# Image 0's row maxima from float32 products without stacks, the ramp written out per engine, and the second pair's inverse transform on GpSimd

**Profile.** How to read it: one execution, slowest core, us unless ns; L and a number is a source line. 1 busy time by engine, 2 the same in 40 slices (tenths; PEclk the granted TensorE clock), 3 DMA queues, 4 the chain that set the end, 5 groups by cost and what they waited for, 6 DMA issues and landing times.

```text
span 154.5 us, 2578 instructions; the slowest of 8 cores (152.4 to 154.5 us)
## 1 busy us (share of the span) xinstructions
PE 119.1 (77%) x872; PEld 83.5 (54%) x872; DVE 114.5 (74%) x308; ACT 65.3 (42%) x140; POOL 37.4 (24%) x50
## 2 busy tenths in 40 slices
PE   0001099978947874989999898999899799899891
PEld 0001088666834543756766475556566365667780
DVE  1687899988994985489767789958995642278893
ACT  3000050015223021085768767657663866732260
POOL 7002900239614014022502600000251026021000
PEclk9999999999987785599999999999999999999999
DMA  4999302301793797502296655115000000000007
GB/s 130 218 273 318 121 0 45 91 0 35 165 254 82 220 252 185 173 24 82 78 172 167 163 151 165 45 54 152 1 4 2 0 4 4 0 0 2 2 5 271
DMA packets 13394, 15.86 MB, mean 103 GB/s; under 512 B 2116, under 2 KB 10436, under 8 KB 13252
## 3 DMA queue, kind: packets, MB, share of 16 engines
q1 hardware_dynamic: 12580, 15.01, 36.1%
q10 hardware_dynamic: 800, 0.68, 1.8%
HBM read 10.34 MB, written 4.19 MB: 94 GB/s over the span
## 4 chain that ended last, share of the span: by engine, by line
PE 51%; DVE 24%; DMA 11%; ACT 5%; issue 5%; POOL 1%; ACTq 1%; SPq 1%; DVEq 0%; POOLq 0%
PE ps_o L1042 9%; PE ps_s L1027 8%; PE ps_m L1014 7%; DMA gw<-gate_w 6%; DVE negm L810 6%; PE ps_a L979 5%; DMA ks<-parts_scratch 4%; PE ps_b L986 4%; PE ps_m L1139 3%; DVE prob L661 3%; PE ps_a L972 3%; PE ps_b L979 2%; DVE xn L785 2%; ACT parts L505 2%; PE ps_a L995 2%
## 5 line engine op out<-in xcount | busy, mean ns | idle before, releaser
L810 DVE TENSOR_REDUCE negm<-ps_m 128x2 f32<-128x512 f32 x64 | 41.4, 682 | 15.9 <-PE ps_m L1014 15.8
L573 ACT ACTIVATE prob<-ps_s 128x512 f32<-128x512 f32 x64 | 36.7, 600 | 18.5 <-PE ps_s L1027 18.1
L1014 PE MATMUL ps_m<-ks,qs 96*128 96x256 bf16 x128 | 25.3, 287 | 1.5 <-DVE negm L810 1.2
L1027 PE MATMUL ps_s<-qs,ks 98*128 98x256 bf16 x128 | 24.0, 274 | 1.5 <-ACT prob L573 1.4
L1064 PE MATMUL ps_s<-w_attn,ident 128*128 128x256 f32 x52 | 16.0, 464 | 4.8 <-DVE gate L691 4.4
L1042 PE MATMUL ps_o<-prob,vaug 128*32 128x256 f32 x256 | 17.1, 385 | 0.0
L1027 PEld LDWEIGHTS ps_s<-qs,ks 98*128 98x128 bf16 x128 | 10.5, 97 | 10.6 <-ACT prob L573 6.4
L1014 PEld LDWEIGHTS ps_m<-ks,qs 96*128 96x128 bf16 x128 | 12.4, 103 | 6.5 <-DVE negm L810 3.1
L1064 PEld LDWEIGHTS ps_s<-w_attn,ident 128*128 128x128 f32 x52 | 11.8, 237 | 7.4 <-issue 4.9
L448 POOL TENSOR_TENSOR parts<-res,parts 128x512 bf16<-128x512 f32 x7 | 8.4, 1202 | 24.1 <-ACT parts L505 24.1
L1060 PE MATMUL ps_o<-gpart,blk 128*128 128x10 f32 x4 | 1.0, 315 | 14.6 <-DVE gpart L661 14.6
(11 more groups left out here) (139 smaller groups left out, 200.2 us busy)
## 6 DMA issues: line engine op xcount, KB each, us to landing
parts_scratch<-parts SPq DMA_DIRECT2D x8, 256.0 KB, 3.1
qs<-parts_scratch SPq DMA_DIRECT2D x16, 128.0 KB, 3.1
ks<-parts_scratch SPq DMA_DIRECT2D x14, 128.0 KB, 2.8
gw<-gate_w SPq DMA_DIRECT2D x1, 1152.0 KB, 9.9
img<-x SPq DMA_DIRECT2D x2, 512.0 KB, 7.7
parts_scratch<-parts SPq DMA_DIRECT2D x8, 128.0 KB, 2.5
qs<-parts_scratch SPq DMA_DIRECT2D x16, 64.0 KB, 2.7
out<-prob SPq DMA_DIRECT2D x4, 256.0 KB, 2.1
```

The lines of the kernel that those rows point to most:

```text
L573: act.activation(flat(prob[:, h % 8]), ps_s[h % 2][:], ACT.Exp, scale=SCALE).then_inc(exp_ok, 1)
L810: dve.tensor_reduce(negm[:, i % 2, half, c, 2 * j:2 * j + 2], scores, AX.X, ALU.max, negate=True).then_inc(max_ok, 1)
L1014: last = pe.matmul(ps_m[g % 3][:, j * T:(j + 1) * T], qs[i % 2][0:KS, 2 * pair + j, c * P:(c + 1) * P], ks[i % 2][0:KS, 2 * pair + j], sta ...
L1027: last = pe.matmul(ps_s[h % 2][:, c * T:(c + 1) * T], ks[i % 2][0:KM, h, c * P:(c + 1) * P], qs[i % 2][0:KM, h], start=True, stop=True)
```

**Old kernel.**

| what | value |
|---|---|
| time, median of 3 | 156.07 us (155.83 to 156.41) |
| profiled execution | 156.25 us, its slowest core's span 154.5 us |
| TensorE busy | 119.1 us (77%) |
| VectorE busy | 114.5 us (74%) |
| ScalarE busy | 65.3 us (42%) |
| GpSimd busy | 37.4 us (24%) |
| 66 to 86 us: TensorE, VectorE, ScalarE busy | 19.20, 16.35, 15.26 us |
| granted TensorE clock at 31.5 to 48.5, 48.5 to 60, 60 to 66 us | 0.90, 0.79, 0.54 |

**Task.**

```python
h = tok(x)                                  # Haar, gates, inverse Haar
x1 = layernorm(h)                           # rows of 256
k = q_like(x1 @ Wk); q = q_like(x1 @ Wq)    # 16 heads of 16
v = k                                       # values are the keys
attn = softmax((q * s) @ (k * s).T)         # s = 256 ** -0.25
h = h + (attn @ v) @ Wo + bo
x2 = layernorm(h); beta = mean(|W|); w_q = clip(round(W / beta), -1, 1)
xn = layernorm(x2) * g + b; gamma = max(|xn|)   # over tokens
h = h + (clip(xn * 128 / gamma) @ w_q) * gamma * beta / 128
```

**Patch.** Image 0 is projected with weights in their plain order (`first_w`), so that a head's 16 rows lie together. Keys (`kx`) and queries (`qx`, once with the even heads' rows kept and once with the odd heads', by the 0/1 columns `parity`) are copied as float32, and image 0's maxima come from float32 products over 32 rows. Its stacks are still made for the scores; their writes now put the heads in order and are 12 DMAs instead of 4. The ramp is one function on each engine in place of slots -4 to -1. The second pair's forward transform goes from GpSimd to VectorE (level 0), its scaling to ScalarE and its whole inverse to GpSimd; image 2's variance, transposes and projection go into slot 0, and the values of image 2 into slot 1.

```diff
+        parity = sb("parity", [P, 2])
+        kx = sb("kx", [P, EC, T])
+        qx = sb("qx", [P, EC, 2, T])
...
-                self.xT, self.f0, self.rest0 = {-1: (11, 13, 15), 0: (6, 8, 11)}.get(s, (0, 3, 5))
-
-                self.f1 = {-1: {}, 0: {3: 2, 12: 3}}.get(s, {7: s + 3} if -3 <= s < -1 else {})
-                self.keys = {-2: 12, 0: 13}.get(s, 7)
-                self.first_maxima = {-1: 8}.get(s, 9)
+                early = s == 0
+                self.xT = {2: 2, 7: 3} if early else {}
+                self.f0 = {3: 2, 9: 3} if early else {}
+                self.f1 = {5: 2, 12: 3} if early else {}
+                self.rest0 = {h + 2: i for h, i in self.f0.items()}
+                self.rest1 = {h + 2: i for h, i in self.f1.items()}
+                self.keys = {1: {3: 2, 7: 3}}.get(s, {})
+                self.first_maxima = 9
...
+            def first_high_to_dram(f):
+                to = parts_dram[0, f].rearrange("a (d h) t -> a h d t", h=HC)
+                sp.wait_ge(high_ok, f + 1)
+                for a in (2, 3):
+                    sp.dma_start(to[a], parts[:, 0, f, a]).then_inc(high_out[0][f], 16)
+                sp.wait_ge(mid_ok, f + 1)
+                for a in (1, 4):
+                    sp.dma_start(to[a], parts[:, 0, f, a]).then_inc(high_out[0][f], 16)
...
+            def ramp():
+                tokens_in(0)
+                first_high_to_dram(0)
+                first_low_to_dram(0)
+                first_high_to_dram(1)
+                stacks_in(0, 0)
+                first_low_to_dram(1)
+                high_to_dram(1, 0)
+                low_to_dram(1, 0)
+                stacks_in(1, 0)
+                high_to_dram(1, 1)
+                low_to_dram(1, 1)
+                stacks_in(0, 1)
+                tokens_in(1)
+                stacks_in(1, 1)
+                for f in range(EC):
+                    high_to_dram(2, f)
+                    low_to_dram(2, f)
...
+            def ramp():
+                for i in range(GI):
+                    rstd(i)
+                for i in range(GI):
+                    for f in range(EC):
+                        low_part(i, f)
+                for l in reversed(range(LEVELS)):
+                    pool.wait_ge(scaled, 2 * LEVELS - 1 - l)
+                    back_rows(pool, seq, 1, l)
+                    last = back_columns(pool, 1, l)
+                    if l:
+                        seq.link(last)
+                last.then_inc(rec_ok, 1)
+                pool.wait_ge(ffn_w_in, 32)
+                for i in range(GI):
+                    add_bias(i)
+                for i in range(GI, NI):
+                    rstd(i)
...
+            def early_queries(f, ps):
+                act.wait_ge(early_dve, f + 1)
+                copy(qx[:, f, 0], ps[:, T:2 * T], parity[:, 0:1]).then_inc(early_act, 1)
...
+            def early(f, ps):
+                dve.tensor_copy(kx[:, f], ps[:, 0:T])
+                dve.tensor_scalar(qx[:, f, 1], ps[:, T:2 * T], parity[:, 1:2], None, ALU.mult).then_inc(early_dve, 1)
...
+                dve.wait_ge(x_in[1], 16)
+                link(forward(dve, seq, 1, 0))
+                variance1(0)
+                variance1(1)
+                normalised1(0)
+                normalised1(1)
+                link(forward(dve, seq, 1, 1))
+                link(forward(dve, seq, 1, 2))
                 dve.wait_ge(gprod, 1)
...
+                rest(0, 0, ps_a)
+                early(0, ps_a)
+                for n in (9, 6, 7, 8, 3, 4, 5):
+                    gate_product(1, n)
+                rest(0, 1, ps_b)
+                early(1, ps_b)
+                gate_product(1, 0)
+                gate_product(1, 1)
+                rest(1, 0, ps_s[0])
+                gate_product(1, 2, last=True)
+                early_piece(0)
+                early_piece(1)
                 gate_logits(1)
...
+                early_piece(2)
+                rest(1, 1, ps_s[1])
                 gate_values(1)
...
+                for n in range(3, HC + 2):
+                    early_piece(n)
+                max_low(0, 0)
+                for n in range(HC + 2, H - 2):
+                    early_piece(n)
                 weight_size()
...
+                    if t.s == 0 and h in (0, 2):
+                        variance1(2 + h // 2)
+                    if t.s == 0 and h in (1, 4):
+                        normalised1(2 + h // 4)
...
+            def early_piece(n):
+
+                half, c, j = n // HC, n % HC // 4, n % 4
+                if n % HC == 0:
+                    pe.wait_ge(early_act, half + 1)
+                if n >= 3:
+                    pe.wait_ge(max_ok, n - 2)
+                rows = slice(2 * D * j, 2 * D * (j + 1))
+                for odd in range(2):
+                    last = pe.matmul(ps_m[n % 3][:, odd * T:(odd + 1) * T], qx[rows, half, odd, c * P:(c + 1) * P],
+                                     kx[rows, half], start=True, stop=True)
+                last.then_inc(msc_ps, 1)
...
+            def ramp():
...
+                pe.wait_ge(xn_ok, 1)
+                transposes(ps_a, xn[:, 0]).then_inc(xnT_ps, 1)
+                wake(1)
+                pe.wait_ge(xnT_ok, 1)
+                pe.wait_ge(first_w_in, 16)
+                for side in range(2):
+                    project(0, 0, side, ps_a)
+                pe.wait_ge(xn_ok, 2)
+                transposes(ps_s[1], xn[:, 1]).then_inc(xnT_ps, 1)
+                for side in range(2):
+                    project(0, 1, side, ps_b)
+                pe.wait_ge(xnT_ok, 2)
+                for side in range(2):
+                    project(1, 0, side, ps_s[0])
+                for n in range(3):
+                    early_piece(n)
+                for side in range(2):
+                    project(1, 1, side, ps_s[1])
+                gate_sums(1)
+                for n in range(3, 6):
+                    early_piece(n)
+                pe.wait_ge(low_ok, 2)
+                pe.wait_ge(early_act, 1)
+                keys_by_token(0).then_inc(v_ps, 1)
+                for n in range(6, HC + 2):
+                    early_piece(n)
+                pe.wait_ge(early_act, 2)
+                maxima_rows(0, 0)
+                for n in range(HC + 2, H - 2):
+                    early_piece(n)
+                pe.wait_ge(low_ok, 4)
+                pe.wait_ge(v_ok, 1)
+                keys_by_token(1).then_inc(v_ps, 1)
...
+                for n in range(H - 2, H):
+                    early_piece(n)
+                pe.wait_ge(res_ok, 2 * GI)
...
+    first_w = np.stack([by_partition(L0_attn_Wq), by_partition(L0_attn_Wk)], axis=1)
```

More of the change, by code:

```diff
@@ L58 @@
 ROUND = 1.5 * 2.0 ** 23
-FIRST_SLOT = -4
 STACK_LOADS = 8
@@ L62, with build @@
 WARM = (9, 8, 2)
-def build(nc, x, gate_w, gate_b, attn_w, ffn_w, rows, out):
+def build(nc, x, gate_w, gate_b, attn_w, first_w, ffn_w, rows, out):
     parts_dram = nc.dram_tensor("parts_scratch", (NI, EC, 2 * PARTS, P, T), BF16, kind="Internal").ap()
@@ L125, in build @@
         w_rows = sb("w_rows", [P, 3, E])
-        wq, wk = (w_attn[:, n] for n in range(2))
+        w_first = sb("w_first", [P, 2, EC, E])
         wo, wf = (w_ffn[:, n] for n in range(2))
@@ L194, in build @@
         mT_ps = sem("mT_ps")
+        early_dve = sem("early_dve")
+        early_act = sem("early_act")
         mhi_ok = sem("mhi_ok")
@@ L266, in run @@
         def run(slot):
-            for s in range(FIRST_SLOT, NI):
+            for s in range(NI):
                 slot(Slot(s))
@@ L374, in low_to_dram, with first_low_to_dram @@
                 sp.dma_start(to[:, LOW], from_[:, LOW]).then_inc(low_out[i % 2][f], 16)
[L376 to L380, removed]
+            def first_high_to_dram(f):
[6 more added lines that the diff above has]
+                    sp.dma_start(to[a], parts[:, 0, f, a]).then_inc(high_out[0][f], 16)
+            def first_low_to_dram(f):
+                to = parts_dram[0, f].rearrange("a (d h) t -> a h d t", h=HC)
+                sp.wait_ge(low_ok, f + 1)
+                for a in (0, 5):
+                    sp.dma_start(to[a], parts[:, 0, f, a]).then_inc(low_out[0][f], 16)
             def stacks_in(i, f):
@@ L388, in stacks_in @@
                 low_keys_in(sp, i, f)
+            def ramp():
[16 more added lines that the diff above has]
+                    low_to_dram(2, f)
             def slot(t):
-                if t.s == FIRST_SLOT:
-                    tokens_in(0)
                 if t.s > 0:
                     max_rows(sp, t.img(0), 1)
-                if t.s >= 0 and t.has(2):
+                if t.has(2):
                     stacks_in(t.img(2), 0)
@@ L400, in slot @@
                 if t.has(3):
[L401 to L415, removed]
-                    stacks_in(t.img(2), 1)
+                    stacks_in(t.img(2), 1)
+                    for f in range(EC):
+                        high_to_dram(t.img(3), f)
+                        low_to_dram(t.img(3), f)
```

(170 more changed lines are left out.)

80 lines of the change are left out of this document (31 added, 49 removed).

**Effect.** Run time went up by 3.3%.

The changed kernel takes 161.25 us (median of 4 runs, 161.06 to 161.42) against 156.02 us before (median of 4, 155.83 to 156.41): a ratio of 1.0331, with a 95% interval of 1.0307 to 1.0356, or 5.2 us slower. The forecast was 154.8 us with a range to 158.8 us. Ratios use undisturbed runs alone; some medians of the experiments hold a disturbed run, and where three of four were disturbed (experiment 5) the one undisturbed run is given.

What follows compares the result with a forecast made beforehand. Image 0's operand loads were taken to bound the ramp, with TensorE almost always busy afterwards. 3 us won, 2.3 us of work added, image 2's values only changing slots: about 1.3 us net, 156.1 - 1.3 = 154.8 us, range 151.3 to 158.8.

Steps and rivals of the forecast that it cites:

- the clock stays up in the ramp: Ramp, ahead of image 0's scores: TensorE's clock was assumed to stay up, a condition of the 1.3 us net gain.
- 3 us won: Slot 0: TensorE waits for image 2 until near 65 us, where the same step came near 68 before.
- 2.3 us of added work: Slot 0: image 2's transposes and first projection add 0.59 + 2 x 0.87 us to a full TensorE.
- The price of a piece: Image 0's maxima in the ramp: two float32 products of 256 columns take 0.87 us, 16 pieces about 14 us.
- the ramp's end at 59 us: TensorE, with image 1's projection and both sets of values between the pieces, is through the ramp near 59 instead of 65.9 us.
- a wait for its normalised rows to 65 us: Slot 0, step 2: TensorE arrives by 62.5 us and waits until image 2 is normalised near 65 us.
- most of the won time is handed back: Slot 0: image 2's added work and the later second pair return most of the ramp's gain; about 1.3 us net remain.
- The reason given for that wait: Second pair: GpSimd's inverse ends near 58 us, token loads start then, and image 2's variance comes at about 62 us.
- The bad case: GpSimd's inverse or the load queue delays the second pair 5 us, slot 0 stands until 70: 159 us; slower overall 0.35.

Runs made afterwards that it cites:

- experiment 5: Changed kernel with TensorE's stop filled by seven 128-row products and one 128-row warming product ahead of each 32-row piece from the fourth on: 168.65 us, without an interval.

**Why the prediction was wrong.**

**The main cause, outright.** TensorE's clock stayed at its lower level, 0.50, from 42 to 72 us, because image 0's maxima now come from products that use 32 of the array's 128 rows, and in these kernels such products neither held nor restored the clock. The number that shows it: the same kernel with these products over 128 rows, same columns and count, has the clock at 1.00 from 48 us on through the rest of the ramp, on all eight cores, and takes 157.4 us instead of 161.25 us. By the ratios to the kernel before (1.0331 and 1.0053) that is 4.3 of the 5.2 us lost (3.9 us by the medians). Filling TensorE's stop of 3.1 us, in which the clock had fallen, with the products left at 32 rows, changed nothing (161.5 us), and the clock fell on all eight cores; with the stop filled and 128 rows it fell on none during these products. Running the old kernel's warming products (products whose result nobody reads) over 32 rows kept them at 629 ns a record where 128 rows give 379 ns, and made that kernel 4.75% slower (164.4 us against 156.5 us).

**The step that failed** is the clause that the clock stays up in the ramp, the stage ahead of image 0's scores. The forecast took it as given, and its sum leaned on it: 3 us won less 2.3 us of added work is 0.7 us, but 1.3 us were taken off, and for the other 0.6 us no row stood. What came in its place is a clock of 0.50 for 30 us, and 4.3 us went with it. TensorE was the busier for it: 10.29 of 11.5 us at 48.5 to 60 us against 7.17 us before, at 0.50 against 0.79. The Trainium skill, "TensorE: Matmul & The Clock Gate", Part 1 (The HAM clock gate), says that the default state is throttled and that activity releases it. The old kernel's warming products agree (634 ns, then 379 ns); the same products over 32 rows did not release it in 16.5 us.

**The price of a piece.** A piece is one sixteenth of image 0's maxima, two products of 256 columns. It was put at 0.87 us, 14 us for all, with a start near 39 us and the ramp's end at 59 us. The first ran at 35.67 us, earlier than forecast. At the lower clock a piece alone took 2.07 us, all 16 kept TensorE busy for 15.8 us, and the ramp ended at 61.9 us, 4.0 us earlier than before and not 6.9 us. Over 128 rows at the higher clock the 0.87 us was about right (16 records, four pieces, in 3.62 us). Over 32 rows at that clock it was wrong both ways: three pieces in a row took 1.15 us, since by the code they sit on different 32-row strips and could overlap, and one between 128-row products took 1.13 us. The Trainium skill, "TensorE: Matmul & The Clock Gate", Part 3 (Packing small matmuls), describes this packing of row strips and gives a speed-up of 3.07 for four. That figure is of a different shape; an estimate from the traces here is 3 x 1.13 / 1.15 = 2.9 for three.

**Image 2's work in slot 0**, the stretch of image 0's scores, was put at 2.3 us of a full TensorE, and a wait for its normalised rows to 65 us. The wait came, 1.8 us to 66.9 us, and with the clock still low slot 0 took 25.3 us instead of 18.4 us. That most of the won time is handed back here was right, and it is the second cause: with the clock restored by 128-row products, slot 0 began 6.3 us earlier than in the old kernel, and the time was still 0.5% above it. There TensorE waited 2.65 us for image 2, and behind the wait the clock fell once more, on all eight cores. When image 2 was also prepared in the ramp, from other data, wait and fall were gone, and the kernel took 154.85 us, ratio 0.9906, or 2.3 us less. How much of those 2.3 us is the wait, how much the clock behind it and how much the four token loads that went away with it was not separated.

**The reason given for that wait was wrong.** The prediction had GpSimd's inverse end near 58 us and the token loads behind it hold the variance. The inverse ended at 54.8 us, its loads were issued at 55.45 and took 2.7 us, and VectorE took up image 2's variance at 63.87 right behind a reduction, with no wait for a load. What held it was its place in VectorE's order, behind the first step of slot 0, which the late end of the ramp had put off. GpSimd's operations of 128 x 512 took 1.26 us, close to the 1.2 us of the forecast.

**Not foreseen.** Two things moved, one for the change and one against. The first pair's inverse was ready 21.8 us into the run instead of 24.4 us. From the gate logits to there it took 7.2 us instead of 9.3 us: beside GpSimd, which no longer works on the second pair at that time, a small subtraction of VectorE had taken 0.86 us instead of 0.17 us, and three scalings of 128 x 3 behind it 1.88 us instead of 0.49 us. That link was read from the traces and not isolated. And slot 1 waited for image 2's stack, whose parts were now made in slot 0: 1.7 us on the slowest core, 0.6 to 1.7 us over the eight, and 0.4 to 0.9 us with 128-row products. The old kernel shows no such wait.

**The bad case was named with the wrong mechanism.** It had 159 us by a late second pair; 161.25 us came by the clock.

**What to carry to other kernels.**

Where TensorE has to stay at its higher clock, look at the rows of its products and not at its busy share alone: here 32-row products made a busy engine that ran at half for 30 us. Work moved to narrow products should be priced at both levels, and checked in the clock row together with the durations of one shape. A start won early is worth only what the next in-order engine can use: here 6.3 us won at slot 0 came to nothing until image 2's preparation moved ahead of it on VectorE.

**What was not expected of the hardware.**

- 32-row products did not raise the clock: 38 records of warming products in a row stayed at 629 ns for 16.5 us, on all eight cores, where 128-row ones in the same place went from 634 to 379 ns.
- With 128-row products between them, 32-row pieces ran for 24 us at a granted 1.00 on six of eight cores; on the other two the clock fell in the last of them, after more than 20 us.
- The granted clock column reads 1.00 at the start of the run while records last 634 ns, as long as those at 0.50 later. At the start the durations, not the column, tell the level.
- Three pieces of 32 rows on neighbouring strips took 1.15 us and one between 128-row products 1.13 us, both at 1.00: the strips ran at the same time, and a 128-row product between them ended that.
- VectorE's subtraction of 128 x 9 took 0.86 us while GpSimd worked and 0.17 us when it did not.
